# The triangular inverse of a gated delta rule: from masked 128x128 levels to compact 32x32 cells

## What was changed

Below level 5 every product is now restricted to the four 32x32 diagonal blocks of a cell, and one unit of work is a whole level of all 16 cells (64 products into one PSUM bank of 512 columns) in place of one head's 4 cells. The inverse and its transpose (`Tc`, `Rc`) are both updated by products, with 32-row operands, so that the transposes and spreads between levels go. `Bc` has a buffer for each level. Level 5 (`join`) and level 6 (`far`) work on 32x32 and 64x64 blocks. The last scaled keys and queries have a buffer of their own (`KQP`); GpSimd computes the small tables of norms, and scales levels 0 and 1 of the next group during the scan. The bank bookkeeping goes into a class `Units`, with the same wait for the last reader of a bank. The core of the diff, less eight columns of indentation; of what it removes, the functions stand above:

```diff
...
 KQ = [sb(f"KQ{j}", [P, 2, WIDE]) for j in range(2)]
-Bl = sb("Bl", [P, LEVELS, 2, 4, P])
-Tm = sb("Tm", [P, CELLS, P])
+KQP = sb("KQP", [P, 2, WIDE])
+Bc = [sb(f"Bc{l}", [P, CELLS, NEAR]) for l in range(SMALL)]
+Aqc = sb("Aqc", [P, CELLS, NEAR])
+Tc = sb("Tc", [P, CELLS, NEAR])
+Rc = sb("Rc", [P, CELLS, NEAR])
+Ysb = sb("Ysb", [P, CELLS, NEAR])
+B5 = sb("B5", [P, CELLS, NEAR])
+BY = sb("BY", [P, CELLS, HALF])
+Tm = sb("Tm", [P, CELLS, HALF])
 R = sb("R", [P, CELLS, P])
 Aqk = sb("Aqk", [P, CELLS, P])
-Ysb = sb("Ysb", [P, 2, 4, HALF])
 S = [sb(f"S{j}", [P, SLOTS, DH]) for j in range(2)]
...
+        if grp == 0:
+            norms(0, grp)
+            scale(1, grp)
+        else:
+            norms(0, grp)
+        scale(2, grp)
+        scale(3, grp)
+        norms(1, grp)
+        for k in (*range(4, LEVELS), LEVELS + 1, LEVELS):
+            scale(k, grp)
+        pool.wait_ge(norm_ready, 2 * (grp + 1))
         for c in range(TPB):
+            scale_y(c, grp)
+            if more and c >= TPB - 2:
+                pool.wait_ge(silu_done, PRE * (grp + 1) + 2 * SLOTS)
+                scale(c - (TPB - 2), grp + 1)
...
+        take_near(0)
+        take_near(1)
+        act.wait_ge(pairs_ready, SMALL * (grp + 1))
+        for j in range(NEARS):
+            last = nc.scalar.activation(Aqk[near(j), :, near(j)], Aqc[near(j), :, :], ACT.Copy)
+        last.then_inc(aqk_spread, 1)
+        take_far(0)
+        act.wait_ge(T_ready, SMALL * (grp + 1))
+        nc.scalar.activation(Tm[near(0), :, near(0)], Tc[near(0), :, :], ACT.Copy)
+        nc.scalar.activation(Tm[near(1), :, near(1)], Tc[near(1), :, :], ACT.Copy).then_inc(tm_spread, 1)
+        take_far(1)
+        act.wait_ge(R_ready, SMALL * (grp + 1))
+        for j in range(NEARS):
+            last = nc.scalar.activation(R[near(j), :, near(j)], Rc[near(j), :, :], ACT.Copy)
+        last.then_inc(r_spread, 1)
+        act.wait_ge(*DU.full(("join", grp)))
+        nc.scalar.activation(Tm[near(1), :, near(0)], cells(bankD[near(1), :], NEAR), ACT.Copy,
+                             scale=-1.0).then_inc(tm_joined, 1)
+        act.wait_ge(*TU.full(("join", grp)))
+        for j in (0, 2):
+            last = nc.scalar.activation(R[near(j), :, near(j + 1)], cells(bankT[near(j), :], NEAR), ACT.Copy,
+                                        scale=-1.0)
+        last.then_inc(r_joined, 1)
+        take_far(2)
+        take_far(3)
+        if more:
+            silu(SLOTS - 1, grp + 1)
+        for h in range(2):
+            act.wait_ge(*TU.full(("far", grp, h)))
+            nc.scalar.activation(R[LOWER, EIGHT * h:EIGHT * (h + 1), UPPER], cells(bankT[LOWER, :], HALF),
+                                 ACT.Copy, scale=-1.0).then_inc(r_whole, 1)
...
+        def tokens(t, j):
+            return slice(t * P + NEAR * j, t * P + NEAR * (j + 1))
+        def diagonal():
+            x = ("diag", grp)
+            pe.wait_ge(silu_done, PRE * (grp + 1))
+            pe.wait_ge(*QU.free(x))
+            for t in range(CELLS):
+                for j in range(NEARS):
+                    last = mm(QU.tile(x)[near(j), t * NEAR:(t + 1) * NEAR], KT[:, tokens(t, j)],
+                              QT[:, tokens(t, j)])
             last.then_inc(Q_written, 1)
+        def pairs(l):
+            x = ("pairs", grp, l)
+            s = 1 << l
+            pe.wait_ge(scaled, NL * grp + l + 1)
+            pe.wait_ge(q_scaled, LEVELS * grp + l + 1)
+            pe.wait_ge(*QU.free(x))
+            for t in range(CELLS):
+                for j in range(NEARS):
+                    out = QU.tile(x)[near(j), t * NEAR:(t + 1) * NEAR]
+                    kq = KQ[l % 2][:, :, tokens(t, j)]
+                    last = mm(out.rearrange("p (w n s) -> p w n s", w=2, s=s), kq[:, 0, :],
+                              kq.rearrange("p w (n two s) -> p w n two s", two=2, s=s)[:, :, :, 1, :])
+            last.then_inc(Q_written, 1)
+        def near_pairs(h):
+            x = ("near", grp, h)
+            pe.wait_ge(scaled, NL * grp + SMALL + 1)
+            pe.wait_ge(q_scaled, LEVELS * grp + SMALL + 1)
+            pe.wait_ge(*QU.free(x))
+            for i in range(EIGHT):
+                t = EIGHT * h + i
+                for rows_ in (LOWER, UPPER):
+                    of = t * P + rows_.start
+                    out = QU.tile(x)[rows_, i * HALF:(i + 1) * HALF]
+                    last = mm(out.rearrange("p (w n) -> p w n", w=2), KQ[SMALL % 2][:, 0, of:of + HALF],
+                              KQ[SMALL % 2][:, :, of + NEAR:of + HALF])
+            last.then_inc(Q_written, 1)
+        def far_pairs(b):
+            x = ("far", grp, b)
+            pe.wait_ge(scaled, NL * grp + LEVELS)
+            pe.wait_ge(q_scaled, LEVELS * (grp + 1))
+            pe.wait_ge(*QU.free(x))
+            for i in range(TPB):
+                of = (TPB * b + i) * P
+                out = QU.tile(x)[LOWER, i * P:(i + 1) * P]
+                last = mm(out.rearrange("p (w n) -> p w n", w=2), KQ[0][:, 0, of:of + HALF],
+                          KQ[0][:, :, of + HALF:of + P])
+            last.then_inc(Q_written, 1)
+        def merge_a(l):
+            x = ("a", grp, l)
+            pe.wait_ge(pairs_ready, SMALL * grp + l + 1)
+            if l:
+                pe.wait_ge(T_ready, SMALL * grp + l)
+            pe.wait_ge(*YU.free(x))
+            for t in range(CELLS):
+                for j in range(NEARS):
+                    last = mm(bankY[near(j), t * NEAR:(t + 1) * NEAR], Bc[l][near(j), t, :],
+                              Tc[near(j), t, :] if l else near_eye[near(j), :])
+            last.then_inc(Y_written, 1)
+        def merge_b(l):
+            pe.wait_ge(y_ready, (SMALL + 1) * grp + l + 1)
+            if l:
+                pe.wait_ge(R_ready, SMALL * grp + l)
+            pe.wait_ge(*DU.free(("t", grp, l)))
+            for t in range(CELLS):
+                for j in range(NEARS):
+                    last = mm(bankD[near(j), t * NEAR:(t + 1) * NEAR],
+                              Rc[near(j), t, :] if l else near_eye[near(j), :], Ysb[near(j), t, :])
+            last.then_inc(D_written, 1)
+            pe.wait_ge(*TU.free(("r", grp, l)))
+            for t in range(CELLS):
+                for j in range(NEARS):
+                    last = mm(bankT[near(j), t * NEAR:(t + 1) * NEAR], Ysb[near(j), t, :],
+                              Rc[near(j), t, :] if l else near_eye[near(j), :])
+            last.then_inc(T_written, 1)
+        def join_a():
+            pe.wait_ge(near_pairs_ready, 2 * (grp + 1))
+            pe.wait_ge(T_ready, SMALL * (grp + 1))
+            pe.wait_ge(*YU.free(("a", grp, SMALL)))
+            for t in range(CELLS):
+                for j in (0, 2):
+                    last = mm(bankY[near(j + 1), t * NEAR:(t + 1) * NEAR], B5[near(j), t, :], Tc[near(j), t, :])
+            last.then_inc(Y_written, 1)
+        def join_b():
+            pe.wait_ge(y_ready, (SMALL + 1) * (grp + 1))
+            pe.wait_ge(R_ready, SMALL * (grp + 1))
+            pe.wait_ge(*DU.free(("join", grp)))
+            for t in range(CELLS):
+                last = mm(bankD[near(1), t * NEAR:(t + 1) * NEAR], Rc[near(1), t, :], Ysb[near(1), t, :])
+            last.then_inc(D_written, 1)
+            pe.wait_ge(*TU.free(("join", grp)))
+            for t in range(CELLS):
+                for j in (0, 2):
+                    last = mm(bankT[near(j), t * NEAR:(t + 1) * NEAR], Ysb[near(j + 1), t, :],
+                              Rc[near(j + 1), t, :])
+            last.then_inc(T_written, 1)
+        def far_a(h):
+            pe.wait_ge(far_pairs_ready, SLOTS * grp + 2 * (h + 1))
+            pe.wait_ge(tm_spread, grp + 1)
+            pe.wait_ge(tm_joined, grp + 1)
+            pe.wait_ge(*YU.free(("far", grp, h)))
+            for i in range(EIGHT):
+                t = EIGHT * h + i
+                last = mm(bankY[UPPER, i * HALF:(i + 1) * HALF], BY[LOWER, t, :], Tm[LOWER, t, :])
+            last.then_inc(Y_written, 1)
+        def far_b(h):
+            pe.wait_ge(far_y_ready, 2 * grp + h + 1)
+            pe.wait_ge(r_spread, grp + 1)
+            pe.wait_ge(r_joined, grp + 1)
+            pe.wait_ge(*TU.free(("far", grp, h)))
+            for i in range(EIGHT):
+                t = EIGHT * h + i
+                last = mm(bankT[LOWER, i * HALF:(i + 1) * HALF], BY[UPPER, t, :], R[UPPER, t, UPPER])
+            last.then_inc(T_written, 1)
...
-        start_pairs(0)
-        start_pairs(1)
+        diagonal()
+        pairs(0)
         norm(6)
         norm(7)
...
+            turn_values(b)
+        pairs(1)
+        for l in range(SMALL):
+            merge_a(l)
+            if more and l < SLOTS:
+                if l == 0:
                     pe.wait_ge(w_loaded, 48 * (grp + 2))
-                project(i, grp + 1)
-            for lag, part in enumerate((pairs, merge_a, merge_b, turn)):
-                if 0 <= n - lag < PAIRS:
-                    part(n - lag)
```

(252 more changed lines are left out.)

571 lines of the change are left out of this document (174 added, 397 removed).

## The computation

```python
q = _short_conv(hidden_states @ Wq, conv_q).reshape(B, T, H, DK)   # k and v in the same way
q = _l2norm(q) * SCALE
k = _l2norm(k)
g_eff = -jnp.exp(A_log)[:, None] * jax.nn.softplus(g_grouped + dt_bias.reshape(H, NG))
beta = jax.nn.sigmoid(hidden_states @ Wb)

def step(S, inp):
    qt, kt, vt, gt, bt = inp
    S = S * jnp.exp(gt)[..., None]
    err = jnp.einsum('bhk,bhkv->bhv', kt, S)
    delta = bt[..., None] * (vt - err)
    S = S + kt[..., None] * delta[:, :, None, :]
    ot = jnp.einsum('bhk,bhkv->bhv', qt, S)
    return (S, ot)
_, o = jax.lax.scan(step, S0, (tm(q), tm(k), tm(v), tm(g_eff), tm(beta)))
y = o * jax.nn.silu(gate)                                           # then a normalisation and Wo
```

## Where the time went without the edit

| | before |
|---|---|
| time, median of 2 runs | 1156.88 us (1156.36 to 1157.40) |
| the profiled execution | 1155.43 us, span of its slowest core 1153.6 us |
| TensorE matmul busy | 995.5 us (86%), 9914 instructions |
| VectorE busy | 664.6 us (58%) |
| ScalarE busy | 465.8 us (40%) |
| GpSimd busy | 330.2 us (29%) |
| mean granted TensorE clock of the profiled core | 0.933 |
| DMA | 88.54 MB, mean 77 GB/s |

### One profiled run, no edit

The page is one execution under the profiler, slowest core; times in us unless marked ns, Lnnn a source line. Parts: engine busy times, 40 slices in busy tenths (PEclk is TensorE's granted clock), DMA queues, the critical chain, the costliest instruction groups (busy, mean ns, idle before and its releaser), DMA issues. The chain is left out here.

```text
span 1153.6 us, 24902 instructions; the slowest of 8 cores (1132.3 to 1153.6 us)
## 1 busy us (share of the span) xinstructions
PE 995.5 (86%) x9914; PEld 723.7 (63%) x9914; DVE 664.6 (58%) x1553; ACT 465.8 (40%) x1347; POOL 330.2 (29%) x169
## 2 busy tenths in 40 slices
PE   6677889978989788898778789994999899998998
PEld 4256776666866667767677655662556466666665
DVE  3867757686767776777764332335985433334433
ACT  3444534624635355344452331111886333333111
POOL 2564441553343633526435200007430000000000
PEclk8888889988989989999897979997999899999999
DMA  4261212322221322202220031303370005000331
GB/s 122 103 198 68 101 50 74 93 85 99 86 73 50 125 76 87 96 3 93 76 83 31 1 111 67 121 21 96 108 236 2 0 1 152 1 1 1 116 114 51
DMA packets 56066, 88.54 MB, mean 77 GB/s; under 512 B 6192, under 2 KB 25104, under 8 KB 55952
## 3 DMA queue, kind: packets, MB, share of 16 engines
q1 hardware_dynamic: 55680, 86.69, 23.3%
q10 hardware_dynamic: 272, 0.26, 0.1%
HBM read 82.74 MB, written 4.19 MB: 75 GB/s over the span
## 5 line engine op out<-in xcount | busy, mean ns | idle before, releaser
L621 POOL TENSOR_TENSOR KQ<-KT,dec 128x2048 f32<-128x2048 f32 x28 | 131.5, 4695 | 129.4 <-PE bankQ L818 112.4
L752 ACT ACTIVATE R<-ktm 32x128 f32<-32x128 f32 x320 | 98.7, 308 | 156.4 <-DVE ktm L1287 153.4
L818 PE MATMUL bankQ<-KQ 128*128 128x128 f32 x896 | 143.1, 309 | 4.7 <-issue 4.5
L818 PEld LDWEIGHTS bankQ<-KQ 128*128 128x128 f32 x896 | 126.1, 215 | 14.0 <-issue 10.5
L818 PE MATMUL bankP<-XT,W 128*128 128x512 f32 x192 | 97.1, 631 | 18.6 <-DVEq L1111 18.6
L1244 DVE TENSOR_TENSOR Bl<-bankQ,mask 128x256 f32<-128x256 f32 x112 | 46.9, 418 | 59.6 <-PE bankQ L818 58.0
L1595 PE MATMUL e_bank_d<-e_dn,e_hT 128*128 128x256 f32 (+1 forms) x288 | 77.1, 398 | 0.0
L818 PE MATMUL bankD<-Ysb,R 128*32 128x32 f32 (+2 forms) x2304 | 64.8, 214 | 13.2 <-issue 13.1
L1646 DVE TENSOR_TENSOR e_hT<-e_sg,e_bank_u 128x512 f32<-128x512 f32 (+2 forms) x54 | 27.2, 508 | 83.0 <-PE e_bank_u L1581 66.5
L818 PE MATMUL bankY<-ktm,Bl 128*32 128x32 f32 x2560 | 41.7, 207 | 32.5 <-DVE Aqk L1245 19.4
L818 PEld LDWEIGHTS bankP<-XT,W 128*128 128x128 f32 x192 | 34.9, 201 | 54.5 <-DVEq L1111 27.3
(11 more groups left out here) (286 smaller groups left out, 2121.2 us busy)
## 6 DMA issues: line engine op xcount, KB each, us to landing
dec<-decay SPq DMA_DIRECT2D x144, 256.0 KB
e_gu<-in_L_ffn_gate_up SPq DMA_DIRECT2D x18, 368.0 KB, 3.0
e_gu<-in_L_ffn_gate_up SPq DMA_DIRECT2D x9, 512.0 KB, 4.4
e_dn<-in_L_ffn_down SPq DMA_DIRECT2D x36, 128.0 KB, 3.2
l_W<-in_L_ffn_kv_wT SPq DMA_DIRECT2D x8, 512.0 KB, 9.5
decay<-KQ SPq DMA_DIRECT2D x9, 256.0 KB, 2.0
W<-in_L_attn_Wv SPq DMA_DIRECT2D x4, 512.0 KB, 5.0
W<-in_L_attn_Wk SPq DMA_DIRECT2D x4, 512.0 KB, 6.0
```

The lines of the kernel that those rows point to most:

```text
L621: nc.gpsimd.tensor_tensor(KQ[k % 2][:, 0, :], KT[:, :], d, ALU.mult).then_inc(scaled, 1)
L752: last = nc.scalar.activation(out[near(j), :, near(j)], source[near(j), :, :], ACT.Copy)
L818: return nc.tensor.matmul(out, lhsT, rhs, start=first, stop=last)
```

## Measured

New time over old: 1.065, so slower.

| | before | after |
|---|---|---|
| time, median | 1156.86 us | 1232.4 us |
| ratio to before | | 1.065, 95% interval 1.0624 to 1.0677 |
| span of the slowest core, profiled | 1153.6 us | 1223.6 us |
| TensorE matmul busy, instructions | 995.5 us, 9914 | 966.2 us, 15660 |
| VectorE, ScalarE busy | 664.6, 465.8 us | 515.7, 393.6 us |

In some executions of every kernel here the cores run in a slower state: the times are medians of all executions and the ratios are of the fast ones alone, and without the slow ones no median moves by more than 1.5 us.

What follows compares the result with a forecast made beforehand. It took TensorE's in-order queue as the bound, VectorE close behind: 59 us work, 7 hand-overs, 12 stops make 78 in place of 88; with 3 saved ahead, 13 for each of four groups: 1157 - 52 = 1105 us, 1070 to 1150 (80%).

Steps and rivals of the forecast that it cites:

- about 3 us for each group: Ahead of the stretch, shrunken diagonal products and two levels scaled earlier would save about 3 us in each of four groups.
- A level's products take 1.8 us, and all small products of a stretch 37: From first level to joins: 128 small instructions per level's products take 1.8 us; about 2,600 in the stretch take 37 us.
- 12 us of stops for each group: Small bursts outrunning the supply of instructions, twice as many and in longer bursts, would cost 12 us in each group.
- 59 us of work: TensorE's work in a group's stretch: 37 us small instructions, 10 wide levels, 8 projections, 4 key transposes.
- 7 us for hand-overs: After level 4, with no neighbour head to fill the waits between levels, hand-overs would add 7 us to a stretch.
- The side of the slower outcome: A 4.66 us gap in every level plus lower-clock bursts: stretch 115 us, kernel near 1250 us; slower by over 2%: 0.11.

## Afterwards

### Why the prediction was wrong

**The main cause.** TensorE's instructions reach it in blocks of 256 (16 KB), and a new block costs some 3.5 us, however small its products are. The change raises the matmul instructions from 9914 to 15660, nearly all into bursts where 128 matmuls with their weight loads run in 1.3 to 1.9 us. The engine then waits for its own program. In the waits of the trace (slowest core of each profiled execution) the block's products stand at "issue", for nothing that the profile shows, for 157 us, and before for 31 us. With 1024 small matmuls alone behind the kernel, with nothing to wait for, 128 still came every 3.5 to 3.7 us, in float32 and in bfloat16 alike. With the columns of the merges doubled and the instructions unchanged the kernel took 1233.64 us against 1232.4. With 640 of a group's matmuls (those of the transposed inverse) replaced by VectorE transposes it took 1159.34 us, level with the kernel before: 73 us less, 3.65 us for each 128 matmuls taken out.

**Where the time went.** The four stretches from a group's first level to its last key transpose grew from 351.5 to 465.8 us, 114 us together. All the rest of the span became 44 us shorter: the first stretch begins 14 us earlier, and the parts between the stretches took 52 to 55 us each in place of 64. The prediction had put this gain at about 3 us for each group, 12 in all. So it erred both ways: 32 us too little here, and far more in the stretches, where it expected some 40 us less in all and 114 more came.

**"A level's products take 1.8 us, and all small products of a stretch 37": right.** A level's took 1.3 us at the higher clock and up to 1.9 at the lower one, and those of the second group, with the small joins, 37 us.

**"12 us of stops for each group": the step that failed.** In the second group the stops sum to 38 us. The cause was named, but its size was scaled from the gaps of the kernel before as if they were accidents, twice as many for twice the instructions. Before, small bursts of 32 lay between wide products that took 1.1 us for 8 instructions, so the packets of the second group came 3.7 to 11.3 us apart, 5.5 in the median, and most arrived in time. In the new order a block of small products alone lasts under 2 us, and 16 of 24 packets came too late. What should have been done: count the blocks. About 3000 matmuls with weight loads are some 23 blocks, 24 packets in the trace; at the 3.7 us between packets that the kernel before shows beside its own stop (274.17 to 277.87 us), they need 85 us at least, where 59 us of work and 12 of stops were summed. That alone forecasts no gain in the stretch, not yet the loss: the measured 115.8 us have the packets 4.4 us apart in the mean, for the next two reasons.

**"59 us of work": too small as well.** TensorE was busy for 74.4 us in the second group's stretch, no less than the 75.0 before. Four projections were put at 8 us and took 14, and the products and merges of the two wide levels were put at 10 and took 16; some 4.5 us of transposes of queries and values, which now fall into the stretch, had no term. The granted clock between 240 and 340 us was 0.66 to 0.76, where the kernel before had 0.83 to 1.00. This follows from the stops: in the small matmuls alone the clock was 0.55, and with wider ones of the same count 0.95. It is a smaller cost than the stops: with doubled columns the clock rose from 0.849 to 0.885, the last 22 us of the stretch took 2 us less in the mean of all cores and groups, and the kernel's time stayed. How much of the 115.8 us the clock alone accounts for isn't shown.

**Decay loads share the way.** Where the decay load of a level is on the DMA engines, the next packet of instructions comes later, and a stop grows from 1.5 to some 3 to 5 us. With the loads cut to one partition the kernel took 1183.44 us, 49 less; 36 of them are shorter stops.

**"7 us for hand-overs": came out lower.** In the second group four waits of TensorE on VectorE and ScalarE, from the last 32x32 level on, took 0.8 us each.

**The side of the slower outcome.** The prediction named a way to 115 us for the stretch: a stop of 4.66 us in each of seven levels, and all bursts at the lower clock. It was given 1 chance in 10, since how often a block runs out was not counted. The stretch took 115.8 us, but that the two agree so closely is luck: the stops were 16 and not 7 and took 38 us in place of 33, the small products took 37 in place of 53, projections, wide products and key transposes 33 in place of 22, and the hand-overs half of their 7. Its total of 1250 us was 18 too high, as the rest of the block became shorter by more than it had.

The Trainium skill, page "Runtime: NRT & Kernel Launch", section "Instruction fetch mechanics", says that instructions arrive in blocks of 16 KiB, 256 each, fetched by the sequencer while it executes the current block, so that crossing a block is "mostly hidden". The trace agrees on the block (124 packets, 2.03 MB, and stops 127 or 128 matmuls with their weight loads apart). On the hiding the measurement differs, and it decides: it held in the kernel before, where 8 of the second group's 12 packets came without a stop, and not in bursts of 32-column products, where a block that runs in 1.2 to 1.9 us costs 3.5 us or more.

### What to carry to other kernels

Count instructions as well as columns: in bursts longer than a block of 256 instructions, a TensorE matmul with its weight load that lasts under about 28 ns (3.5 to 3.7 us for 128) is paid at 28 ns, so cutting a product into more and smaller tiles there saves nothing. Wider products at the same count came at no cost here, and what another engine took over gave back 3.65 us for each 128 matmuls. Look for gaps at "issue" that recur every 128 matmuls. Small products spread among wide ones, as in the kernel before, had few such gaps; keep large loads away from their bursts, which was worth up to 49 us here.

### What the runs showed of the hardware that was not expected

- Four 32x32 tiles in turn with 128 float32 columns ran at 28 ns each (29.79 us for 1056), as long as with 32 columns (3.5 to 3.7 us for 128): from 32 to 128 columns the added ones cost nothing.
- A bfloat16 product is one matmul instruction and a float32 product two (1024 products in the bfloat16 stretch, 512 in the float32 one, 1024 instructions in each); at the same beat bfloat16 makes twice the products.
- An instruction block's own transfer took 0.9 to 1.0 us in four blocks of the last group (0.9 to 1.4 in the second), and the products went on 1.3 to 1.4 us after its end: most of the 3.5 us is not transfer.
- A stop shows as a wait for no other engine. The page's chain of the kernel after has "issue" at 0%, as it covers only the end of the span, and the share of busy time says nothing of it (81% with 20 packets fewer, 79% with them); the idle column of the product groups does.
